# First attention: five batches to a key group, three slots in the ring, both halves of a group issued together

## What was changed

Key groups have five batches (seven groups instead of six) and `krep` three slots, with the slot as its first axis. Both halves of a group are issued together behind the queries of a step (`KEYS_IN`), and `KEYS_AT` projects the groups in slots 2, 7, 12, 17 and 22 instead of 2, 10, 16 and 22. The shift rows of the second and third slots are loaded before the first batch, and GpSimd zeroes the third slot. The loads of "sel", "cg" and "kg" are issued three to a step from step 5 on.

```diff
--- before.py
+++ after.py
@@ -64,7 +64,8 @@
 
 PAIRS = NH * NT
 NPC = -(-PAIRS // P)
-KGROUP = 512 // NT
+KGROUP = 5
+assert KGROUP * NT <= 512
 KGROUPS = -(-NB // KGROUP)
 VGROUP = 512 // P
 NEG = -1e30
@@ -83,12 +84,13 @@
 SHIFTS = 2
 SROWS = SHIFTS * NH
 assert TROWS + SROWS == P
-KSLOTS = 2
+KSLOTS = 3
 KRING = KSLOTS * KGROUP
 VSLOTS = 3
-SPARE = (("k", 0), ("k", 1), ("v", 0), ("v", 1), ("k", 2), ("v", 2), ("v", 3), ("k", 3), ("v", 4), ("k", 4), ("v", 5), ("v", 6), ("k", 5), ("v", 7))
-KEYS_AT = {2: 2, **{6 * g - 8: g for g in range(3, KGROUPS)}}
-VALUES_AT = {4 * v - 3: v for v in range(1, NB // VGROUP)}
+KEYS_AT = {5 * g - 8: g for g in range(2, KGROUPS)}
+VALUES_AT = {4 * v - 3 - (v == 5): v for v in range(1, NB // VGROUP)}
+KEYS_IN = {b + b % 2: g for b, g in KEYS_AT.items()}
+SPARE = (("k", 0), ("k", 1), ("v", 0), ("v", 1), ("k", 2), ("v", 2), ("k", 3), ("v", 3), ("k", 4), ("v", 4), ("v", 5), ("k", 5), ("v", 6), ("k", 6), ("v", 7))
 assert [("k", KEYS_AT[b]) if b in KEYS_AT else ("v", VALUES_AT[b]) for b in sorted([*KEYS_AT, *VALUES_AT])] == list(SPARE[3:])
 VROWS = 32
 QRING = 4
@@ -101,8 +103,8 @@
 FFN_AT = 14100
 FOLD_END = FOLD_AT + 10 * F1
 L0X_SHAPES = (
-    (BF16, NPAIR, 2, KRING, NT), (F32, VSLOTS * VGROUP, D), (BF16, QRING, NPAIR, 2 * P), (F32, 2, NH, P), (F32, 2, NH, VROWS),
-    (F32, KGROUP * NT), (F32, KGROUP * NT), (BF16, NPART, KGROUP * NT), (F32, 2 * P), (F32, 2 * P),
+    (BF16, KSLOTS, NPAIR, 2, KGROUP, NT), (F32, VSLOTS * VGROUP, D), (BF16, QRING, NPAIR, 2 * P), (F32, 2, NH, P), (F32, 2, NH, VROWS),
+    (F32, KGROUP * NT), (F32, KGROUP * NT), (BF16, NPART, KGROUP * NT + KGROUP * NT % 2), (F32, 2 * P), (F32, 2 * P),
     (BF16, 2, NPART, 2 * P), (F32, 2 * P), (F32, D), (F32, P), (BF16, P), (BF16, SROWS), (F32, 2, D), (F32, 2, P),
     (F32, 2, D), (F32, 2, P))
 L0X_FLOATS = sum(math.prod(s[1:]) // (1 if s[0] is F32 else 2) for s in L0X_SHAPES)
@@ -177,7 +179,7 @@
         lst = {n: [sb(f"{n}_{k}", [P, 2, m]) for k, m in (("st", 8), ("mv", 2))] + [sb(f"{n}_{k}", [P, 2]) for k in ("ve", "rs")]
                for n in ("f", "r")}
         hseg = sb("hseg", [P, NPC, NH])
-        WORK, W_ALL, W_L2 = 24200, 8192, 2 * H2 + C2 * D
+        WORK, W_ALL, W_L2 = 24240, 8192, 2 * H2 + C2 * D
         assert L0X_FLOATS <= WORK and NB * NT <= W_ALL - 4096
         arena = sb("arena", [P, WORK + W_ALL + W_L2])
         wA = arena[:, WORK:WORK + W_ALL]
@@ -459,7 +461,7 @@
             slot, n = g % KSLOTS, b1 - b0
             for t, (_, part) in sorted(enumerate(TERMS), key=lambda term: term[1][1]):
                 l0k.wait(e, f"k{part}", 0, g + 1)
-                e.dma_start(krep[h * HROWS + t:(h + 1) * HROWS:len(TERMS), :, h, slot * KGROUP:slot * KGROUP + n, :].rearrange("r g b t -> r g (b t)"),
+                e.dma_start(krep[h * HROWS + t:(h + 1) * HROWS:len(TERMS), slot, :, h, 0:n, :].rearrange("r g b t -> r g (b t)"),
                             kparts[h * P // 2:(h + 1) * P // 2, part, 0:n * NT]).then_inc(s_kin[slot], 16)
 
         def keys_taken(e, g):
@@ -633,8 +635,7 @@
                 step(b, b // 2, b % 2)
 
         def zeros_of_keys(slot):
-            own = krep[0:TROWS, :, :, slot * KGROUP:(slot + 1) * KGROUP, :]
-            return own.rearrange("p g h b t -> p (g h) (b t)").bitcast(F32)
+            return krep[0:TROWS, slot].rearrange("p g h b t -> p (g h b t)").bitcast(F32)
 
         def spare(n):
             return ps[:, 7, 0:n]
@@ -727,16 +728,15 @@
                         t += n
 
             def shift_rows(slot):
-                own = krep[TROWS:P, :, :, slot * KGROUP:(slot + 1) * KGROUP, :]
-                e.dma_start(own.rearrange("p g h b t -> p (g h) (b t)").bitcast(U16),
+                e.dma_start(krep[TROWS:P, slot].rearrange("p g h b t -> p (g h) (b t)").bitcast(U16),
                             A["c_shift"].rearrange("p (a c) -> p a c", a=NH)).then_inc(s_shift_in, 16)
 
             def keys_in(g, h):
 
                 if g == 0:
                     e.wait_ge(s_const, 5)
-                if g == 1:
-                    e.wait_ge(s_vinit, 4)
+                if g in (1, 2):
+                    e.wait_ge(s_vinit, 3 + g)
                 if g >= KSLOTS:
                     l0x.wait(e, "st_ps", key_group(g - KSLOTS)[1] - 1, 4)
                 half_keys_in(e, g, h)
@@ -766,30 +766,28 @@
             queries_in(1)
             load("ctx2", *LOADS["ctx2"])
             part_of_x(2)
+            shift_rows(1)
+            shift_rows(2)
             queries_in(2)
             keys_in(1, 0)
             keys_in(1, 1)
+            later = [(group, pair_) for group in ("sel", "cg", "kg") for pair_ in LOADS[group]]
             for s in range(LEAD, STEPS_ALL):
                 b = 2 * (s - LEAD)
-                g = b // KGROUP + 1
-                if b % KGROUP == 0 and KSLOTS <= g < KGROUPS:
-                    keys_in(g, 0)
                 queries_in(s)
-                if b % KGROUP == 0 and KSLOTS <= g < KGROUPS:
-                    keys_in(g, 1)
-                if s == QRING:
-                    shift_rows(1)
+                if b in KEYS_IN:
+                    keys_in(KEYS_IN[b], 0)
+                    keys_in(KEYS_IN[b], 1)
                 if s in (LEAD, LEAD + 1):
                     part_of_x(s - LEAD + 3)
-                if s == LEAD + 2:
-                    load("sel", *LOADS["sel"])
-                if s == LEAD + 3:
-                    load("cg", *LOADS["cg"])
-                if s == LEAD + 4:
-                    load("kg", *LOADS["kg"])
+                if s > LEAD + 1:
+                    for group, pair_ in later[3 * (s - LEAD - 2):3 * (s - LEAD - 1)]:
+                        load(group, pair_)
                 if LEAD + 5 <= s < LEAD + 13:
                     load("l0f", LOADS["l0f"][s - LEAD - 5])
 
+            for group, pair_ in later[3 * (STEPS_ALL - LEAD - 2):]:
+                load(group, pair_)
             l0x.wait_end(e, "xup")
             l0r.wait_end(e, "lg")
             def factors(k):
@@ -1357,7 +1355,7 @@
                 for k, p0, p1 in A_BANKS:
                     l0x.wait(e, "smax", b - 1, k + 1)
                     for g in range(p0, p1):
-                        m = mm(ps[:, k, (g - p0) * 2 * NT:(g - p0 + 1) * 2 * NT], qrep[0:TROWS, ring, g, cols], krep[0:TROWS, g, :, b % KRING, :])
+                        m = mm(ps[:, k, (g - p0) * 2 * NT:(g - p0 + 1) * 2 * NT], qrep[0:TROWS, ring, g, cols], krep[0:TROWS, b // KGROUP % KSLOTS, g, :, b % KGROUP, :])
                     m.then_inc(l0x["s_ps"], 1)
 
             def shift_turn(b):
@@ -1370,12 +1368,12 @@
                 ring, cols = query_cols(b)
                 if k == 0:
                     l0x.wait(e, "shift", b, 1)
-                    if b % KGROUP == 0 and b < KRING:
-                        e.wait_ge(s_shift_in, 16 * (b // KGROUP + 1))
+                    if b in (0, KGROUP):
+                        e.wait_ge(s_shift_in, 16 * (KSLOTS if b else 1))
                 l0x.wait(e, "p", b, k - 1)
                 for j in range(4):
                     h = 4 * k + j
-                    m = mm(ps[0:NT, st_bank(b, k), j * P:(j + 1) * P], krep[:, h // 2, h % 2, b % KRING, :], qrep[:, ring, h // 2, cols])
+                    m = mm(ps[0:NT, st_bank(b, k), j * P:(j + 1) * P], krep[:, b // KGROUP % KSLOTS, h // 2, h % 2, b % KGROUP, :], qrep[:, ring, h // 2, cols])
                 m.then_inc(l0x["st_ps"], 1)
 
             def attend(b, half):
@@ -2855,6 +2853,7 @@
             e.memset(zeros_of_keys(1), 0.0).then_inc(s_vinit, 1)
             e.wait_ge(s_const, 4)
             front_rstd(0)
+            e.memset(zeros_of_keys(2), 0.0).then_inc(s_vinit, 1)
             front_rstd(1)
             split_queries(0)
             front_rstd(2)
```

## What the kernel has to compute

```python
# x: (32,128,128), ctx: (32,77,128), 16 heads of 8
h = layernorm(x)
q = (h @ Wq.T + bq).reshape(32, 128, 16, 8)
k = (ctx @ Wk.T + bk).reshape(32, 77, 16, 8)
v = (ctx @ Wv.T + bv).reshape(32, 77, 16, 8)
att = softmax(einsum('bnhd,bthd->bhnt', q, k) / sqrt(8))
x = x + tanh(g_xattn[0]) * (einsum('bhnt,bthd->bnhd', att, v).reshape(32, 128, 128) @ Wp.T + bp)
# then: expert-choice feed-forward, and three more layers (not touched by the change)
```

## Where the time went without the edit

| | |
|---|---|
| median of 3 runs | 622.9 us (622.77 to 627.12) |
| profiled execution's own time | 625.27 us |
| its span on the slowest core (5) | 623.5 us |
| spans of the 8 cores | 609.8 to 623.5 us |
| PE (TensorE) busy | 539.8 us, 87% of the span |
| VectorE busy | 384.6 us, 62% |
| ScalarE busy | 285.7 us, 46% |
| GpSimd busy | 192.4 us, 31% |
| PE on the chain that ended last | 67% of the span |
| DMA queue q1 | 40058 packets, 35.53 MB, 20.8% of 16 engines |

### Profiler output for the unedited kernel

How to read it: one execution, slowest core, us unless ns; L and a number is a source line. 1 busy time by engine, 2 the same in 40 slices (tenths; PEclk the granted TensorE clock), 3 DMA queues, 4 the chain that set the end, 5 groups by cost and what they waited for, 6 DMA issues and landing times.

```text
span 623.5 us, 13029 instructions; the slowest of 8 cores (609.8 to 623.5 us)
## 1 busy us (share of the span) xinstructions
PE 539.8 (87%) x4735; PEld 423.0 (68%) x4735; DVE 384.6 (62%) x1193; ACT 285.7 (46%) x678; POOL 192.4 (31%) x306
## 2 busy tenths in 40 slices
PE   2799989999994767979989887998898997789898
PEld 1477757777773557868478774655566775589897
DVE  6569869898864954438753343865766555773311
ACT  2257757787771333355533241333342213455443
POOL 5446546646421120100570022546010163220000
PEclk9779989999996798899969997999998998799999
DMA  6734443333201173256000054000000000000000
GB/s 144 210 105 115 116 100 98 88 99 89 64 17 38 36 224 92 78 137 188 2 1 1 2 157 114 1 1 1 1 1 5 7 1 1 2 1 0 1 10 9
DMA packets 40553, 36.72 MB, mean 59 GB/s; under 512 B 7805, under 2 KB 33989, under 8 KB 40362
## 3 DMA queue, kind: packets, MB, share of 16 engines
q1 hardware_dynamic: 40058, 35.53, 20.8%
q10 hardware_dynamic: 432, 0.36, 0.2%
HBM read 25.38 MB, written 0.26 MB: 41 GB/s over the span
## 4 chain that ended last, share of the span: by engine, by line
PE 67%; DVE 13%; ACT 7%; DMA 5%; issue 5%; SPq 2%; POOL 1%; DVEq 0%; ACTq 0%; POOLq 0%
PE ps L1247 62%; PE ps L1251 5%; ACT arena L831 3%; DMA arena<-bfly_dn_dram 2%; DMA arena<-bfly_up_dram 1%; DVE x L2485 1%; ACT arena L860 1%; DMA arena<-arena 1%; DVE arena L441 1%; DVE smx L2203 1%; SPq L462 1%; DVE arena L2324 1%; DVE arena L2432 1%; SPq L715 1%; DMA b<-b_dram 1%
## 5 line engine op out<-in xcount | busy, mean ns | idle before, releaser
L1247 PE MATMUL ps<-arena 128*77 128x128 bf16 (+11 forms) x3500 | 386.1, 297 | 27.1 <-DMA arena<-bfly_dn_dram 3.8
L1247 PEld LDWEIGHTS ps<-arena 128*128 128x128 f32 (+7 forms) x3500 | 297.8, 151 | 86.1 <-issue 33.4
L831 ACT ACTIVATE arena<-ps 128x128 f32<-128x128 f32 (+6 forms) x207 | 71.5, 373 | 71.0 <-PE ps L1247 46.9
L909 ACT ACTIVATE arena<-ps 77x512 f32<-77x512 f32 x128 | 75.2, 592 | 36.2 <-PE ps L1247 34.7
L1251 PE MATMUL ps<-eye,arena 128*128 128x128 f32 (+3 forms) x302 | 57.7, 292 | 13.2 <-DVE arena L441 4.6
L1251 PEld LDWEIGHTS ps<-eye,arena 128*128 128x128 f32 (+3 forms) x302 | 35.7, 145 | 35.5 <-issue 23.3
L2203 DVE TENSOR_REDUCE smx<-ps 128x6 f32<-128x462 f32 (+1 forms) x96 | 52.1, 572 | 9.3 <-PE ps L1247 8.5
L1228 ACT ACTIVATE arena<-ps,b 128x256 f32<-128x256 f32 x64 | 26.9, 471 | 25.4 <-PE ps L1247 25.0
L447 POOL TENSOR_TENSOR veps<-mv,eps 128x2 f32<-128x2 f32 (+1 forms) x12 | 2.3, 194 | 111.3 <-DVE mv L435 111.3
L2116 DVE SCALAR_TENSOR_TENSOR x<-ps,comb,x 128x128 f32<-128x128 f32 x32 | 9.7, 346 | 35.6 <-PE ps L1247 35.5
L1247 PE MATMUL ps<-arena,w0x 128*128 128x256 f32 (+2 forms) x44 | 20.5, 560 | 10.6 <-DMA b<-b_dram 6.2
(11 more groups left out here) (282 smaller groups left out, 751.0 us busy)
## 6 DMA issues: line engine op xcount, KB each, us to landing
arena<-arena SPq DMA_DIRECT2D x96, 64.0 KB, 2.0
arena<-arena SPq DMA_DIRECT2D x54, 57.8 KB
arena<-w_dram SPq DMA_DIRECT2D x8, 256.0 KB, 3.2
arena<-w_dram SPq DMA_DIRECT2D x1, 2048.0 KB, 10.1
arena<-bfly_up_dram SPq DMA_DIRECT2D x7, 256.0 KB, 3.1
arena<-bfly_dn_dram SPq DMA_DIRECT2D x7, 256.0 KB, 2.8
x<-x_dram SPq DMA_DIRECT2D x3, 512.0 KB, 5.7
arena<-wkv_dram SPq DMA_DIRECT2D x1, 1024.0 KB, 7.7
```

Source lines behind the costliest of these rows:

```text
L831: e.activation(out_, in_, ACT.Copy).then_inc(s[name], 1)
L909: e.activation(PT0[0:NT, b % 2, 4 * k:4 * k + 4, :].rearrange("p h q -> p (h q)"), ps[0:NT, st_bank(b, k), :], ACT.Exp, scale=HD ** -0.5). ...
L1247: return e.matmul(o_, lhsT, rhs, start=start, stop=stop)
```

## Measured

The edit saved 0.93% of the run time.

| | before | after |
|---|---|---|
| median of 14 runs each, taken in turn | 625.95 us | 619.88 us |
| range | 622.77 to 674.23 | 616.92 to 623.26 |
| ratio, with its 95% interval | | 0.9907 (0.9878 to 0.9936) |
| profiled execution's own time | 625.27 us | 620.86 us |
| its span on the slowest core | 623.5 us (core 5) | 619.0 us (core 2) |

Runs in a slower state of the chip (674.23 us is one) are left out of the ratios and averages. The ratio stands for 5.8 us of 622.9 (4.0 to 7.6). The span averaged over the eight cores and over the runs is 617.5 us for the kernel before (17 runs, taken beside the experiments) and 611.9 us after (14 runs): 5.7 us less.

A forecast was written before the change was run, and what follows sets the result against it. TensorE was taken to bound the first attention; -4.2 us for the wait, +1.2 for the extra key group and -0.5 at the start gave -3.5 us, so 619.4 us, range 616.0 to 622.8.

The forecast's parts named there:

- The cause: First attention, batch 12's slot: TensorE waited 2.82 us for keys issued late, behind twelve weight loads on the sync queue.
- The wait: First attention, the 9.92 us slot before batch 12: the whole 4.17 us over an ordinary 5.75 us slot comes back.
- One more group of keys to project: First attention's slots: seven key groups instead of six cost 1.2 us, 0.87 of it matmul, the rest waiting for its copy.
- The start: Before the first batch: about 0.5 us gained, since the first key group has a sixth fewer columns; an estimate.
- The third slot: Key ring: with three slots the third group waits for no free slot; its halves go out together two steps earlier.
- The other side: First attention: queries behind 7.9 us of keys and three loads come late, one or two 4.2 us waits return; 625 us.

## Review

### Why the prediction held, and where its sum was off

**The cause was right.** The prediction read a 9.92 us slot (TensorE's work on one batch), in it a wait of 2.82 us named "issue" before the first maxima of batch 12, and a queue that issued twelve weight loads ahead of that batch's key group as one thing. It was: on the seven cores that waited there TensorE went on 1.64 to 1.83 us after the queue had issued the last key DMA, and with the loads alone spread, three to a step of two batches, and the ring of two slots and the groups of six as before, the wait was gone on every core and the attention's last batch came 3.54 us earlier on the mean of the eight cores. The whole change brought 4.94 us there, and a ratio of device times of 0.9907 (0.9878 to 0.9936), 5.8 us of 622.9. The spans, averaged over cores and runs, say the same: 617.5 us before, 613.6 with the loads alone spread, 611.9 with the whole change. So the main cause of the gain is that the weight loads no longer stand in the sync queue in front of keys that are due; it is shown.

**The number was luck in part.** The forecast of 619.4 us came within 0.5 us of the median after because two misses met: the saving was 5.8 us (4.0 to 7.6) where 3.5 were forecast, and the kernel before took 625.95 us over 14 runs, 3 us more than the 622.9 that the forecast started from.

The Trainium skill says in "DMA: Bandwidth & Descriptors", section "Anatomy of one DMA — SWDGE (gpsimd) path", that a semaphore wait of a DMA happens on the issuing sequencer before dispatch. The traces agree for the sync engine: with a ring of two slots instead of three its own waits for a free slot rose from 1.0 to 8.2 us on core 0, and the queries behind one such wait left at 112.32 us instead of 109.68. The Trainium skill calls the time to initiate a DMA "usually small relative to the DMA itself" in "DMA: Bandwidth & Descriptors", section "Issuing engines are not separate DMA queues". Here one key DMA takes about 0.65 us to issue and lands within 1.83 us behind that, so issuing is a quarter of it, and it adds up: six take 3.93 us. The measurement decides: for the keys of batch 12 the queue's issue time is the resource that ran out.

**The wait: forecast 4.17 us, measured about 3.** The prediction took back all that the 9.92 us slot had over an ordinary one of 5.75. The stretch from batch 9 to 16, counted at a PE row that each batch has once, shrank by 3.78 us with the change and by 3.71 with spread loads alone, on the mean core; core 5, on which the sum was read, was among the worst (25.24 us from batch 9 to 13, the mean 24.28). About 0.7 us of it is not that wait but a lost time in slot 8 on four cores that the prediction had not seen. There TensorE stood 0.44 to 1.56 us between two matmuls with no semaphore to wait for, and went on 1.27 to 1.35 us after a late packet of the queue that the page lists as "q8 instruction"; the DMA engines were busy for a share of 0.72 to 1.03 from 69 to 73 us on these cores, 0.40 to 0.60 on the others. With the loads spread the share was 0.29 to 0.46 and no core stood. With the whole change but the loads in runs of twelve, nine and two again, behind the key group, the share reached 0.90, the packet came at 60.7 to 63.7 us instead of 69.4 to 70.7, and no core stood. So the run of loads most likely cost time in a second way, by delaying instructions; that is argued, not shown.

**One more group of keys to project: forecast 1.2 us, measured 1.05** (4.44 to 5.49 us for the slot that now projects keys).

**The start: forecast 0.5 us, measured 0.9** to the first batch, and 0.6 more over the first eight. The three kernels with groups of five reach the first batch at 25.0 to 25.6 us, the two with groups of six at 26.5 and 26.7. That fewer columns did it was only argued. Kernels of one kind differ by 0.6 us, and the cores of one kernel by more: in the kernel before, the row of batch 8 starts at 63.67 us on core 3 and at 67.41 on core 6, where TensorE's granted clock from 36 to 42 us was 1.00 and 0.50. A part of what the start gained may be when that clock rose; no run separates the two.

**A term was missing from the sum.** A projection of values moved from slot 17 to 16 and the projection of keys beside it from 16 to 17. From batch 16 to 19 the kernel takes 15.35 us with the new order, 16.39 with the old one and 16.44 with the old one and spread loads: 1.04 us. A wait of 0.64 us before the projection of values, for VectorE's update of x, was there on every core with the old order and on none with the new. No run moved these alone.

**Together:** -0.9 and -0.6 at the start, +1.05 for the group, -3.78, -1.04 and +0.3 from batch 19 on make the 4.94 us. The forecast of 3.5 us had the cause and its largest term, and fell short by the start and the swapped slots. The 4.94 us are of one profile of each kernel; over all runs the mean core gained 5.7 us, and where the other 0.7 came from is not settled.

**The third slot was not needed.** The prediction had the third slot of the ring let the key group of batch 12 go out early. With two slots the stretch from batch 9 to 16 took 34.87 us against 34.94 with three, and the ratio to the kernel before was 0.9894 (0.9814 to 0.9974). What made these keys early was their place in the queue: with three slots, both halves issued together and the loads in runs again, they left ahead of the loads and no core waited for them. No run separates the joint issue from the groups of five.

**The other side did not come.** The prediction's fear was that queries and keys would be late behind 7.9 us of keys and three loads. In the whole change no core waited for either from 46 us to the last batch. It was no idle fear: with the whole change but the loads in runs again five cores waited 0.6 to 2.5 us for the key group of batch 15, and with two slots one core waited 2.9 us for queries behind a group of keys.

### What to carry to other kernels

A DMA queue is an engine with its own budget: add up issue times and set each against the moment its data is wanted, and move what nobody waits for behind what is due, a few at a time. A wait named "issue" can be a DMA that left late; compare several cores, and see whether the distance from the end of the issue to the end of the wait stays the same while both move, as it did on seven cores here. Undo each part of a change by itself: here the cheap part, the order of the loads, brought most of the gain (3.54 of 4.94 us), and the third slot none that could be measured.

### What was not expected of the hardware

The time from the end of the last key DMA's issue to the end of TensorE's wait was the same within 0.2 us on seven cores (1.64 to 1.83 us), with the next weight load issued right behind that DMA. It need not be: in the kernel with two slots one core went on 3.17 us after the last of its queries was issued, another 1.46 us.

The cost of a wait went beyond its length: in the stretch with 2.82 us of waiting, 75 to 90 us, TensorE's granted clock was 0.89 on average, so part of it ran at the lower of the two levels, 1.2 GHz, and the slot lost 4.17 us in all; without the wait the clock was 1.00. It was not so on every core: on the two that waited 1.04 and 1.57 us for these keys the clock stayed at 1.00, on the five that waited 1.99 to 2.82 us it was 0.77 to 0.89.

TensorE stood for up to 1.56 us where the kernel has no wait at all. Between 25 and 190 us, in the profiles of all five kernels, there are four such stands over 0.25 us, and each ended 1.27 to 1.35 us after a packet of the "instruction" queue had landed. So bulk loads can, it seems, delay an engine's own instructions, and such a wait too is named "issue".
